# Stores of the split weight chunks issued from GpSimd's queue instead of SyncE's, in the first batch

## The edit

The 24 stores leave SyncE's program and are issued by GpSimd, each group at a fixed place behind one of its high halves of query or key tiles; the last eight follow the last statistics. The waits of SyncE for landed stores, ahead of the core phase, remain. In the diff, a pair `(0, 3)` is the fourth query tile and `(1, 3)` the fourth key tile.

```diff
-            def store_split(n):
-
-                w, c, t = SPLITS[n]
-                sp.wait_ge(s_wlo, n + 1)
-                src = ws[:, t] if t < 4 else pt[:, t - 4].rearrange("p (a k) n -> p a k n", a=2)
-                sp.dma_start(w_split[w, c].rearrange("p a (k n) -> p a k n", k=NK), src).then_inc(s_wst[t], 16)
...
                 load_raw(WVI, 2)
-                store_split(4)
-                store_split(5)
                 load_raw(WV, 3)
-                store_split(6)
-                store_split(7)
                 load_raw(WVI, 3)
-                store_split(8)
-                store_split(9)
                 load_raw(WV, 0)
-                store_split(10)
                 load_raw(WO, 0)
-                store_split(11)
                 load_raw(WO, 1)
-                store_split(12)
-                store_split(13)
                 load_raw(WVI, 0)
-                store_split(14)
                 load_raw(WO, 2)
-                store_split(15)
                 load_raw(WO, 3)
...
+            def store_split(n):
+
+                w, c, t = SPLITS[n]
+                pool.wait_ge(s_wlo, n + 1)
+                part = ws[:, t] if t < 4 else pt[:, t - 4].rearrange("p (a k) n -> p a k n", a=2)
+                pool.dma_start(w_split[w, c].rearrange("p a (k n) -> p a k n", k=NK), part).then_inc(s_wst[t], 16)
+
+            STORES_AFTER = {(0, 3): (0, 1), (0, 7): (2,), (0, 11): (3,), (0, 15): (4, 5), (1, 3): (6, 7),
+                            (1, 6): (8, 9), (1, 7): (10, 11), (1, 10): (12, 13), (1, 11): (14, 15)}
+
             def head(b):
 
                 for j in range(H):
                     qk_high(b, 0, j)
+                    for n in STORES_AFTER.get((0, j), ()) if b == 0 else ():
+                        store_split(n)
...
                 for j in range(H):
                     qk_high(b, 1, j)
+                    for n in STORES_AFTER.get((1, j), ()) if b == 0 else ():
+                        store_split(n)
...
                 if b == 0:
                     statistics(G_V1)
+                    for n in range(16, 24):
+                        store_split(n)
```

## The program it belongs to

```python
h = layernorm(x)
q = rms_norm(h @ q_w + q_b, nq_s)                     # 512 -> 16*128
k_txt, v_txt = rms_norm(txt @ k_w + k_b, nkt_s), txt @ v_w + v_b      # context[:, 257:]
k_img, v_img = rms_norm(img @ ki_w + ki_b, nki_s), img @ vi_w + vi_b  # context[:, :257]
out = sdpa(q, k_txt, v_txt) + sdpa(q, k_img, v_img)
x = x + out @ o_w + o_b
h = layernorm(x)                                      # feed-forward, 512 -> 1408 -> 512
x = x + bitlinear(silu(bitlinear(h, w1)) * bitlinear(h, w3), w2)      # int8 rows, ternary weights
```

## The kernel as it stood

| | |
|---|---|
| time, median of 3 runs | 1288.61 us (1288.44 to 1289.57) |
| profiled execution | 1286.78 us, span 1285.0 us |
| busy in the span: PE, DVE, ACT, POOL | 92%, 84%, 70%, 35% |
| busy from 80 to 120 us: PE, DVE, ACT, POOL | 28.85, 37.26, 39.28, 11.34 us of 40 |
| busy from 120 to 160 us: PE, DVE, ACT, POOL | 13.25, 22.61, 36.73, 7.09 us of 40 |
| highest rate that the DMA engines reached in one of 40 slices | 388 GB/s |
| GpSimd's first operation of attention | 184.59 us |

### Its profile

One profiled execution on the slowest core, in us unless ns is written; L12 is line 12 of the kernel. 1 busy time (PEld: TensorE's weight loads), 2 busy tenths in 40 slices (PEclk: granted clock), 3 DMA queues, 4 the chain that ended last, 5 costly groups with the idle time before them and its releaser, 6 DMA issues.

```text
span 1285.0 us, 21041 instructions
## 1 busy us (share of the span) xinstructions
PE 1183.2 (92%) x6167; PEld 607.5 (47%) x6167; DVE 1076.9 (84%) x3014; ACT 898.6 (70%) x2024; POOL 455.1 (35%) x959
## 2 busy tenths in 40 slices
PE   4976289999899999999899999998999999998997
PEld 2455234444345844444358544443486444444443
DVE  6898578999858889999579699996797999958884
ACT  6999838877338767876297588771875887737674
POOL 0332104555114335554034255550241555522320
PEclk9987689999999999999999999999999999999998
DMA  9859577998595859998968599989776899793443
GB/s 349 308 197 388 201 294 157 188 219 158 111 276 165 287 175 237 185 200 156 254 191 248 192 205 185 221 151 209 248 207 236 195 187 210 134 301 86 105 110 86
DMA packets 404819, 263.80 MB, mean 205 GB/s; under 512 B 348225, under 2 KB 365249, under 8 KB 393442
## 3 DMA queue, kind: packets, MB, share of 16 engines
q1 hardware_dynamic: 404440, 262.39, 77.9%
q10 hardware_dynamic: 266, 0.08, 0.0%
HBM read 138.91 MB, written 36.86 MB: 137 GB/s over the span
## 4 chain that ended last, share of the span: by engine, by line
PE 47%; DVE 12%; issue 8%; ACT 4%; POOL 2%; DMA 1%; DVEq 0%; ACTq 0%
PE psum L1747 13%; PE psum L1748 13%; PE psum L1749 13%; PE psum L1967 5%; DVE ring L1626 4%; ACT ring L1105 3%; PE psum L1977 3%; POOL snmax L872 2%; DVE ring L1610 2%; DVE xres L1578 1%; DVE smax L1610 1%; DMA pt<-ring 1%; DVE qt L1636 0%; DVE kt L1243 0%; DVE fhm L1687 0%
## 5 line engine op out<-in xcount | busy, mean ns | idle before, releaser
L1105 ACT ACTIVATE ring<-ring,snmax 128x257 f32<-128x257 f32 (+1 forms) x512 | 254.7, 499 | 120.4 <-POOL snmax L872 120.4
L1747 PE MATMUL psum<-xc,ws 128*128 128x255 f16 (+2 forms) x768 | 241.0, 314 | 23.1 <-ACT ring L998 10.4
L1748 PE MATMUL psum<-xc,ws 128*128 128x255 f16 (+2 forms) x768 | 240.8, 314 | 0.0
L1749 PE MATMUL psum<-xc,ws 128*128 128x255 f16 (+2 forms) x768 | 240.7, 313 | 0.0
L1610 DVE CUSTOM_DVE_ANT_0 ring<-psum,rob,rq 128x257 f32<-128x257 f32 (+1 forms) x512 | 225.2, 479 | 2.6 <-PE psum L1749 2.6
L1626 DVE SCALAR_TENSOR_TENSOR ring<-ring,srp 128x257 f16<-128x257 f32 (+1 forms) x512 | 223.3, 481 | 0.4 <-ACT ring L1114 0.3
L872 POOL TENSOR_SCALAR snmax<-smax 128x2 f32<-128x2 f32 x256 | 85.5, 334 | 278.1 <-DVE smax L1610 277.9
L882 POOL TENSOR_SCALAR ring<-ring,srec 128x255 f16<-128x255 f32 x256 | 140.9, 550 | 25.4 <-DMA pt<-ring 1.3
L1114 ACT ACTIVATE ring<-ring,srp 128x257 f16<-128x257 f32 x256 | 127.8, 499 | 1.5 <-POOL srp L878 1.5
L1747 PE MATMUL psum<-ws,qt 128*128 128x512 f16 x256 | 98.7, 385 | 11.6 <-DVE qt L1636 11.6
L1747 PEld LDWEIGHTS psum<-xc,ws 128*128 128x128 f16 x768 | 76.8, 100 | 63.4 <-issue 22.2
(11 more groups left out here) (252 smaller groups left out, 2494.4 us busy)
## 6 DMA issues: line engine op xcount, KB each, us to landing
ws<-w_split SPq DMA_DIRECT2D x50, 1024.0 KB, 6.6
ws<-w_split SPq DMA_DIRECT2D x60, 512.0 KB, 5.3
w_split<-ws SPq DMA_DIRECT2D x16, 1024.0 KB, 5.2
w_split<-pt SPq DMA_DIRECT2D x8, 1024.0 KB, 8.6
vt<-in_L_ffn_w_dram SPq DMA_DIRECT2D x8, 704.0 KB, 9.2
ffn_t<-vt SPq DMA_DIRECT2D x3, 1408.0 KB, 10.5
qt<-in_L_xattn_q_w_dram SPq DMA_DIRECT2D x8, 512.0 KB, 9.7
vt<-in_ctx_dram SPq DMA_DIRECT2D x4, 1024.0 KB, 6.1
```

Of the source, the lines that this page charges most:

```text
L1105: e = act.activation(exps(n)[:, c0:c1], exps(n)[:, c0:c1], ACT.Exp, bias=snmax[:, n % 8, k:k + 1], accum_out=ssum[:, n % 8, k:k + 1])
L1747: pe.matmul(dst, lh, rh, start=first, stop=False)
L1748: pe.matmul(dst, lh, rl, start=False, stop=False)
L1749: return pe.matmul(dst, ll, rh, start=False, stop=last)
```

## Expected

The prediction took ScalarE to bound the first batch's head, with attention starting only when all 24 chunks are split. Its terms, 2.5 + 6 + 1 = 9.5 us, all on the path, gave 1298 us, range 1292.5 to 1303.5.

## Measured

Run time went up by 1.0%.

| | before | after |
|---|---|---|
| time, median of 4 runs | 1288.53 us (1287.43 to 1289.57) | 1302.74 us (1300.90 to 1302.88) |
| ratio to before | | 1.0101 (95% interval 1.0089 to 1.0114) |
| span of the profiled execution | 1285.0 us | 1300.9 us |
| first operation of attention on GpSimd | 184.59 us | 197.69 us |
| ScalarE's waits for a store out of `pt`, 0 to 205 us | 3.3 us in 2 | 16.5 us in 6 |

The account below looks back on a forecast made before the run.

Parts of the forecast that it names:

- two main terms: The losses at the two places in pt in the first batch's head: 2.5 us and 6 us.
- ScalarE bounds this part, and SyncE's loads gain almost nothing: First batch's head: ScalarE runs almost without a gap from 84 to 167 us; a load gains 0.3 us.
- First pinch: Second pt place, overwritten at 115.38 us before: its store, behind GpSimd's eighth key half, lands late, 2.5 us lost.
- Second pinch: ScalarE's WO 0 and WO 1 wait for four stores behind the twelfth key half; WO 1 starts 6 us late.
- GpSimd's issue time adds 1 us: Issuing the stores on GpSimd takes time there and adds perhaps 1 us.
- Third pinch: WO 2 and WO 3, behind the last statistics: costs ScalarE about 4 us, hidden by VectorE's value constants.
- The way to the other side: Stores land side by side in under 4 us, both pinches vanish behind ScalarE's earlier 2.90 us wait; faster 0.03.

## Afterwards

### Why the prediction was right, and which term was too small

The prediction was 1298 us, in a range of 1292.5 to 1303.5; the change took the kernel from 1288.53 to 1302.74 us (ratio 1.0101, 1.0089 to 1.0114), and, measured once more, from 1288.88 to 1301.28 us. The direction and the mechanism were right; the first measurement lies 0.8 us inside the upper end of the range, because one of the two main terms was half of what it cost.

**The main cause.** A place for split halves can be overwritten only once its store has landed. The change issues the stores behind GpSimd's eighth and twelfth key halves instead of when the chunk is split, two stores out of `ws` ahead of the two out of `pt` that ScalarE needs next. ScalarE, which bounds the first batch until attention, waited 5.00 + 0.52 us and 9.15 + 0.41 us for them, 15.1 us where it had waited 0.44 + 2.90. Attention began 13.1 us later, and nothing made that up. With all stores left on GpSimd's queue and only stores 8 to 15 moved to where their chunks are ready, the kernel took 1286.18 us (ratio 0.9969, 0.9952 to 0.9986). With the stores on SyncE's queue and held back to the late moments, it took 1300.78 us beside 1301.28 us for the changed kernel. The moment is the cause; the queue is worth about 1 us (0.5 us between these medians, 1.2 us between their starts of attention).

**Step by step.** A pinch is a point where ScalarE comes to overwrite a place in `pt` and its store is still under way.

- *ScalarE bounds this part, and SyncE's loads gain almost nothing.* Right. The load of WV, chunk 3, went out at 72.13 us instead of 71.36, in a run in which ScalarE was by then 1.1 us late, and from 84 us on no load was what ScalarE waited for. Nor did ScalarE ever wait for a store out of `ws`, as the prediction had it.
- *First pinch, behind the eighth key half, put at 2.5 us, 1 to 4.* This is the term that was too small: ScalarE waited 5.5 us against 0.44, so it cost 5.1 us, and 6.1 us in a second profile (5.75 + 0.83 us). The estimate took the median landings of the page, 5.2 to 8.6 us. The kernel before already spoke against that: this very store, issued at 102.71 us, took 12.6 us to land, and its landing is what ended the wait at 115.38. In the changed kernel four stores are issued within 3 us. From the first issue at 108.73 to 121.75, when the second place in `pt` came free, 13.0 us passed, with the DMA engines full (share 1.01 from 110 to 120 us). The reckoning by bytes that the second pinch got, 10.8 us from the first issue, gives 119.5 us, and 121.8 us with the 2.3 us from the last bytes to the free place that the next step shows.
- *Second pinch, behind the twelfth key half, put at 6 us by bytes over the rate.* Nearly right: 9.56 us of waits against 2.90, 6.7 us. From the first issue at 133.11 to 146.80, when the last place came free, four stores took 13.7 us where the estimate had 10.8. The first 0.9 us moved nothing; from 133.11 to 144.50 the DMA engines moved 366 GB/s, 4.17 MB, which are the bytes of the four stores; in the last 2.3 us they were at a share of 0.04. So the estimate had the bytes right and left out 3 us around them. That the term still came out is partly luck: the working starts the stores at 127.5 us, where the first went out at 126.7 once the 6.4 us by which everything was late are taken off, and its 138.3 us for the last landing mean 4.7 us lost, which the prediction, allowing 4 to 8, put at 6. The Trainium skill, "DMA: Bandwidth & Descriptors", section "Anatomy of one DMA — SWDGE (gpsimd) path", gives about 2.0 us plus bytes over 436 GB/s for one transfer; as an estimate from that page four in a row are 11.6 us. The trace agrees with the slope, as the two places came free 2.42 us apart, for 1.05 MB; the whole took 2.1 us longer than that estimate.
- *GpSimd's issue time adds 1 us.* A store takes 0.53 us of GpSimd, against 0.32 us of SyncE's queue; in the one key half that had to queue behind two of them the delay was under a microsecond. No run shows a cost of the issue time by itself. Beside the same late stores on SyncE's queue the changed kernel was 0.5 us slower by the medians and 1.2 us by the start of attention, and part of that is stores that came free 0.4 us later in a group of four.
- *Third pinch, the two stores behind the last statistics, about 4 us on ScalarE, hidden by VectorE.* It was 1.4 us in place of 4, and hidden: from the start of the high half of WO, chunk 1, to the start of attention it took 50.97 us before and 50.89 us after.
- *The way to the other side, 1288 us, if stores on a queue free of loads land in under 4 us.* The landings were 4.2 to 10.8 us in the second pinch. Yet the kernel with stores 8 to 15 issued early did come out at 1286.18 us, for another reason than stores that land in under 4 us, see below.

With the measured terms, 5.1 + 6.7 us give 11.8 of the 13.1 us. The rest is what lay ahead of the first pinch: ScalarE reached it 1.2 us late. In the profile of the changed kernel it had waited 0.91 us for TensorE at the fourth query tile, at 36 us, before GpSimd had issued any store (40.24 us). A second profile had no such wait and issued the first group of four 1.0 us earlier, at 107.69 us; there the group took 14.1 us instead of 13.0, and attention started at 197.78 us, 0.1 us from the other. Why the group took longer is not shown.

### What to carry to other kernels

Before moving a transfer to another engine's program, look up who waits for its landing, and put it where its data is ready and the issuing engine is idle; the instruction in front of it in that program is a new wait (in this kernel the second group of stores sat ready for 10 to 18 us, most of it while GpSimd was idle). In a ring of places a store is as urgent as a load: the next writer needs it landed. Reckon several transfers issued together by their bytes over the rate, counted from the first issue, and add what lies around the bytes (3 us here); don't take the median landing of a page, but look up how long the very transfer in question took (12.6 us here, against a median of 8.6). Send first the one that is waited for: with only the order within the late groups turned round, the kernel took 1295.02 us.

### What the runs showed that I had not expected

With all stores on GpSimd's queue and stores 8 to 15 issued as soon as their chunks are split, the kernel was faster than before the change: 1286.18 us against 1289.11 us. The DMA issues from 113 to 132 us, of before and then of that kernel:

```profile
w_split<-ws SPq DMA_DIRECT2D x2, 1024.0 KB, 6.8
w_split<-pt SPq DMA_DIRECT2D x2, 1024.0 KB, 11.8
vt<-in_L_xattn_o_w_dram SPq DMA_DIRECT2D x2, 1024.0 KB, 14.1
ring<-in_L_xattn_vi_w_dram SPq DMA_DIRECT2D x1, 1024.0 KB, 9.9
```

```profile
w_split<-ws POOLq DMA_DIRECT2D x2, 1024.0 KB, 8.3
vt<-in_L_xattn_o_w_dram SPq DMA_DIRECT2D x2, 1024.0 KB, 16.3
w_split<-pt POOLq DMA_DIRECT2D x2, 1024.0 KB, 10.1
ring<-in_L_xattn_vi_w_dram SPq DMA_DIRECT2D x1, 1024.0 KB, 15.6
```

The stores out of `pt`, issued at the same moments to 0.3 us (118.10 and 120.36 against 118.39 and 120.65), landed 1.7 us sooner by the median; the second of them, for which ScalarE had waited, took 10.6 us instead of 13.2. The stores out of `ws` ahead of them landed 1.5 us later, and the loads issued around them later too, 5.7 us for the chunk of `vi_w` and 2.2 us for the two of `o_w`. So the stores did not become faster in general (on the whole page the median out of `ws` is 7.2 us, against 5.2 before); the one that mattered did. ScalarE no longer waited 2.90 us for a store, and nobody waited for these loads; for a chunk of `o_w` loaded before them ScalarE did wait 0.95 us, until 120.23 us, as it had not before. All in all attention started at 182.27 us, 2.3 us earlier. The Trainium skill, "DMA: Bandwidth & Descriptors", section "Issuing engines are not separate DMA queues", says that transfers of all issuing engines run on the same 16 DMA engines and interleave, and that issuing from several saves only the time of issue. The trace agrees that the total is shared, at 412 GB/s before and 422 GB/s in this kernel from 118 to 128 us; but who lands first changed, and with it the time, by 0.3% (0.1 to 0.5%), so here it was not only the time of issue that was saved.

Profiles of one kernel also differ behind the first batch. The changed kernel was 13.1 us behind before at the start of attention, and 15.9 us at the end of its profiled execution, while the medians differ by 14.2 us, and by 12.4 us when measured once more. Over the profiles of all the kernels the time from the start of attention to the end goes from 1099.2 to 1103.7 us, and two profiles of one and the same kernel, the one with late stores on SyncE's queue, have 1101.2 and 1103.7 us. Where these differences come from was not traced.
